# Head written out through body 2 in a new order on all engines; turn 3's taps summed on TensorE; loads in another sequence

### What is the reference?

```python
y = relu(batchnorm(conv1x1(x, 64 -> 16)))
wdyn = conv1x1(y, 16 -> 9)                              # one weight per tap and pixel
h = sum over 9 taps of shifted(x, tap) * wdyn[tap]      # reshaped to (4, 4096, 64)
h = concatenate([cls_tok, h], axis=1)                   # 4097 tokens
z = layernorm(h)
Q, K, V = xpos_rope(z @ W_Q), xpos_rope(z @ W_K), z @ W_V
h = h + ((Q K^T) * gamma ** (n - m), m <= n) V
z = layernorm(h)
gate = z @ Wg + bg; mask = one_hot(top_k(gate, 2)).sum()
h = h + sum over e of mask[e] * (gelu(z @ W1[e] + b1[e]) @ W2[e] + b2[e])
```

### What was edited?

All five lists of the head are written out in a new order, through body 2, and the loop begins at body 3 (STEADY). The nine taps of turn 3 are summed on TensorE with the identity, as those of turn 2, and copied out by ScalarE; GpSimd's additions begin with turn 4. The first tables and the rows of turn 2 are loaded ahead of the second pair's image, the rows of turn 3 ahead of the remaining tables, the rows of turn 4 ahead of the second pair's weights. The two multiplications with the tables (cosines, sines) can stand apart. The loop's own order is the same. Cut to its core:

```diff
         def pool_adds(q):
-            return (TAPS - 1) * max(q - 2, 0)
-
-        BODIES = range(-2, LAST + 2)
+            return (TAPS - 1) * max(q - 3, 0)
+
+
+        STEADY = 3
...
             weights(0)
-            sp.wait_ge(conv1_done, 2)
-            sp.dma_start(ximg[:, :], x[1]).then_inc(ld_x[2], 16)
             sp.dma_start(cos_t[:, 0:NT], tabcos[:, 0:NT]).then_inc(ld_tabs, 16)
             sp.dma_start(sin_t[:, 0:NT], tabsin[:, 0:NT]).then_inc(ld_tabs, 16)
             load_xt(2)
+            sp.wait_ge(conv1_done, 2)
+            sp.dma_start(ximg[:, :], x[1]).then_inc(ld_x[2], 16)
+            load_xt(3)
             sp.dma_start(cos_t[:, NT:], tabcos[:, NT:]).then_inc(ld_tabs, 16)
             sp.dma_start(sin_t[:, NT:], tabsin[:, NT:]).then_inc(ld_tabs, 16)
-            load_xt(3)
+            load_xt(4)
             weights(1)
...
             rsqrt(0, 1)
             rsqrt(1, 0)
+            rsqrt(0, 2)
+            adds(4, 1, 3)
             rsqrt(1, 1)
-            rsqrt(0, 2)
-            adds(3, 1, 9)
+            adds(4, 3, 6)
             rsqrt(0, 3)
-            adds(4, 1, 3)
+            adds(4, 6, 9)
+            adds(5, 1, 3)
             rsqrt(1, 2)
-            adds(4, 3, 9)
-            for f in range(1, LAST + 2):
+            adds(5, 3, 6)
+            rsqrt(0, 4)
+            adds(5, 6, 9)
+            adds(6, 1, 3)
+            rsqrt(1, 3)
+            adds(6, 3, 6)
+            rsqrt(0, 5)
+            adds(6, 6, 9)
+
+            for f in range(STEADY, LAST + 2):
...
+            def tap_out(q):
+                act.wait_ge(tap_ps, TAPS * (q - 1))
+                act.activation(h1[q % 3][:, :, :], zb[2][:, :].rearrange("p (c d) -> p c d", d=D), ACT.Copy)\
+                   .then_inc(tap_sb, 1)
+
+            relu(1, 0)
+            relu(1, 1)
             square(0, 1)
+            wd_bias(1, 0)
+            wd_bias(1, 1)
+            z_out(1)
             square(1, 0)
-            for r in range(2):
-                relu(1, r)
-            for r in range(2):
...
-            z_out(1)
+            tap_out(2)
+            qt_out(1)
+            kt_out(1)
+            square(0, 2)
+            pz_out(1)
+            z_out(2)
             f1_high(0)
             f2_high(0)
-            kt_out(1)
...
 
-            def tap_mm(lo, hi):
+            def tap_mm(q, lo, hi):
 
                 for k in range(lo, hi):
-                    pe.wait_ge(tap_mul, 6 + 2 * (k // 3) + 2)
+                    if k == 0:
+                        if q == 2:
+                            pe.wait_ge(wd_sb, 4)
+                        else:
+                            pe.wait_ge(tap_sb, q - 2)
+                    pe.wait_ge(tap_mul, 6 * (q - 1) + 2 * (k // 3) + 2)
                     pe.matmul(zb[2][:, :], ident[:, :], prod[:, k].rearrange("p c d -> p (c d)"),
                               start=k == 0, stop=k == TAPS - 1).then_inc(tap_ps, 1)
 
...
+            conv2_mm(1, 0)
+            conv2_mm(1, 1)
+            tap_mm(2, 0, 4)
             z_mm(1)
+            tap_mm(2, 4, 5)
             qk_mm(1)
-            gt_mm(0)
-            pe.wait_ge(wd_sb, 4)
-            tap_mm(0, 3)
...
+            qt_mm(1)
             kt_mm(1)
-            qt_mm(1)
-            tap_mm(3, 4)
-            score_mm(1)
-            tap_mm(4, 5)
             pe.wait_ge(h1_first, 1)
             du_mm(1)
-            tap_mm(5, 7)
+            gt_mm(0)
+            score_mm(1)
+            tap_mm(3, 0, 2)
             pz_mm(1)
-            tap_mm(7, 9)
+            tap_mm(3, 2, 3)
             at_mm(1)
+            tap_mm(3, 3, 4)
+            z_mm(2)
+            qk_mm(2)
...
             pe.wait_ge(du_used, 2)
             gate_mm(0)
             gt_mm(1)
-            z_mm(2)
+            tap_mm(3, 7, 9)
+            pe.wait_ge(f1_lo, 3)
+            f2_mm(0)
             pe.wait_ge(gate_read, 1)
             gate_mm(1)
-            f2_mm(0)
-            qk_mm(2)
-            pe.wait_ge(tap_sb, 1)
             for s in range(6):
                 w1_mm(0, s)
-                if s > 1:
-                    w2_mm(0, s - 2)
+            qt_mm(2)
+            for e in range(2):
+                w2_mm(0, e)
+            kt_mm(2)
...
-                    elif q == 3:
-                        dve.wait_ge(tap_ps, 3 * di + 3)
+                    elif q < 5:
+                        dve.wait_ge(tap_ps, TAPS * (q - 3) + 3 * di + 3)
                     else:
                         dve.wait_ge(pool_sum, pool_adds(q - 2) + 3 * di + 2)
                 at = xt[q % 2][:, :, b, di, :]
...
+            norm_mean(1, h2[0], 0)
+            norm_sub(1, h2[0], 0)
+            mul(2, 3)
             norm_scale(0, 1, ztok[1])
-            norm_scale(1, 0, z2tok)
-            for i in range(4):
-                mul(2, i)
-            dve.wait_ge(ld_tabs, 32)
-            spin(1)
-            k_fold(1)
-            q_fold(1)
             for i in range(4, 6):
                 mul(2, i)
-            f1_low(0)
-            ffn_weights()
+            for i in range(2):
+                mul(3, i)
...
+            spin_cos(1)
+            spin_sin(1)
+            mul(3, 2)
+            q_fold(1)
+            k_fold(1)
+            norm_scale(1, 0, z2tok)
+            dve.wait_ge(tap_sb, 1)
+            norm_mean(0, h1[2], 2)
+            norm_sub(0, h1[2], 2)
+            mul(3, 3)
+            norm_sum(0, 2)
             probs(1)
             states(1)
+            mul(3, 4)
+            norm_scale(0, 2, ztok[0])
+            mul(3, 5)
+            carried(1)
+            mul(4, 0)
             attended(1)
-            carried(1)
             dve.wait_ge(h2_done, 2)
-            norm_centre(1, h2[1], 1)
-            dve.wait_ge(tap_sb, 1)
-            norm_centre(0, h1[2], 2)
+            norm_mean(1, h2[1], 1)
+            norm_sub(1, h2[1], 1)
+            mul(4, 1)
+            ffn_weights()
             norm_sum(1, 1)
-            norm_sum(0, 2)
+            f1_low(0)
+            dve.wait_ge(ld_tabs, 64)
+            spin_cos(2)
+            logits(0)
+            mul(4, 2)
             dve.wait_ge(gt_ps, 1)
             norm_scale(1, 1, z2tok)
-            norm_scale(0, 2, ztok[0])
...
-            norm_centre(0, h1[0], 3)
-            mul(4, 2)
-            norm_sum(0, 3)
-            norm_sum(1, 2)
-            mul(4, 3)
+            mul(4, 4)
             norm_scale(0, 3, ztok[1])
-            mul(4, 4)
             mul(4, 5)
             mul(5, 0)
-
-            for f in range(1, LAST + 2):
+            attended(2)
+            mul(5, 1)
+            dve.wait_ge(h2_done, 3)
...
+            mul(6, 4)
+            logits(3)
+            norm_sum(0, 5)
+            probs(4)
+            states(4)
...
+
+            for f in range(STEADY, LAST + 2):
                 n, t, m = f + 1, f + 2, f + 3
 
                 def muls(q, lo, hi):
```

More of the change, by code:

```diff
@@ L244, in store_out @@
                                  o_t[:, :, :].rearrange("p (c b) d -> p b c d", b=2)[:, b]).then_inc(stored_out, 16)
-            for f in BODIES:
+            for f in range(-1, LAST + 2):
                 if is_turn(f - 1):
                     store_out(f - 1)
-                if is_turn(f + 6, 4):
+                if is_turn(f + 6):
                     load_xt(f + 6)
@@ L286, in adds @@
             def adds(q, lo, hi):
-                if is_turn(q, 3):
+                if is_turn(q):
                     for a in range(lo, hi):
@@ L430, in _ @@
-            qt_out(1)
-            pz_out(1)
-            tap_out()
             square(1, 1)
-            square(0, 2)
             f1_high(1)
-            z_out(2)
+            tap_out(3)
+            f2_out(0)
+            for s in range(3):
+                gelu(0, s)
             f2_high(1)
-            f2_out(0)
-            for s in range(6):
+            gelu(0, 3)
+            square(0, 3)
+            kt_out(2)
+            gelu(0, 4)
+            qt_out(2)
+            for s in range(5, 8):
@@ L440, in _ @@
                 gelu(0, s)
             f2_out(1)
[L442 to L445, removed]
+            pz_out(2)
+            for s in range(3):
+                gelu(1, s)
+            z_out(3)
+            for s in range(3, 6):
+                gelu(1, s)
+            square(1, 2)
             y_out(0)
-            for s in range(6):
+            for s in range(6, 10):
                 gelu(1, s)
-            pz_out(2)
-            gelu(1, 6)
@@ L451, in _ @@
-            gelu(1, 7)
-            square(1, 2)
-            square(0, 3)
-            for f in range(1, LAST + 2):
+            f1_high(2)
+            qt_out(3)
+            gelu(1, 10)
+            kt_out(3)
+            gelu(1, 11)
+            f2_high(2)
+            square(0, 4)
+            for s in range(12, 14):
+                gelu(1, s)
+            scaled(4)
+            pz_out(3)
+            for s in range(14, 16):
+                gelu(1, s)
+            f2_out(2)
+            gelu(2, 0)
@@ new lines, in _ @@
+            z_out(4)
```

(280 more changed lines are left out.)

6 lines of the change are left out of this document (1 added, 5 removed).

### What did one profiled run look like?

The page is one execution under the profiler, slowest core; times in us unless marked ns, Lnnn a source line. Parts: engine busy times, 40 slices in busy tenths (PEclk is TensorE's granted clock), DMA queues, the critical chain, the costliest instruction groups (busy, mean ns, idle before and its releaser), DMA issues.

```text
span 505.8 us, 8722 instructions
## 1 busy us (share of the span) xinstructions
PE 454.0 (90%) x3206; PEld 280.6 (55%) x3206; DVE 376.2 (74%) x735; ACT 292.2 (58%) x601; POOL 211.8 (42%) x159
## 2 busy tenths in 40 slices
PE   4589469526999999999999999999999999999996
PEld 0235257324666666666666666666666666665552
DVE  0279487758798989898989898989898976555400
ACT  2322134203767676767676767676767676765663
POOL 1010225396465656464646464646464632001000
PEclk9999856855999999999999999999999999999999
DMA  8798001010211111211111212121210101010111
GB/s 293 219 420 250 11 1 65 1 64 0 67 22 65 23 64 23 65 22 65 22 66 21 66 21 65 23 66 21 66 22 2 21 2 22 1 23 0 22 21 22
DMA packets 26326, 29.56 MB, mean 58 GB/s; under 512 B 22284, under 2 KB 22668, under 8 KB 25644
## 3 DMA queue, kind: packets, MB, share of 16 engines
q1 hardware_dynamic: 25852, 28.71, 18.2%
q10 hardware_dynamic: 432, 0.30, 0.2%
HBM read 24.22 MB, written 4.79 MB: 57 GB/s over the span
## 4 chain that ended last, share of the span: by engine, by line
PE 86%; DVE 5%; POOL 3%; DMA 2%; issue 1%; ACT 1%; SPq 0%; DVEq 0%; POOLq 0%; ACTq 0%
PE yb L658 24%; PE zb L642 14%; PE zb L643 12%; PE mb L500 5%; PE mb L541 4%; PE mb L567 4%; PE mb L518 3%; PE mb L535 3%; PE mb L623 3%; PE mb L598 3%; POOL h L278 2%; PE mb L582 2%; PE mb L607 2%; PE mb L671 1%; PE mb L691 1%
## 5 line engine op out<-in xcount | busy, mean ns | idle before, releaser
L278 POOL TENSOR_TENSOR h<-h,prod 128x512 f32<-128x512 f32 x98 | 139.2, 1420 | 121.8 <-DVE prod L885 113.0
L378 ACT ACTIVATE hid<-zb 128x512 f32<-128x512 f32 (+1 forms) x264 | 140.5, 589 | 59.6 <-PE zb L643 58.4
L658 PE MATMUL yb<-hid,w_t 128*64 128x512 f32 (+1 forms) x528 | 126.4, 600 | 0.0
L642 PE MATMUL zb<-f_t,w_hi 128*128 128x512 f32 (+1 forms) x264 | 114.1, 432 | 0.6 <-ACT hid L378 0.6
L643 PE MATMUL zb<-f_t,w_lo 128*128 128x512 f32 (+1 forms) x264 | 104.1, 394 | 0.0
L270 POOL TENSOR_TENSOR st<-st,neghalf 128x8 f32<-128x8 f32 (+1 forms) x34 | 54.4, 1602 | 106.0 <-DVE st L859 106.0
L885 DVE TENSOR_TENSOR prod<-xt,wd 128x768 f32<-128x768 f32 x96 | 92.0, 992 | 0.6 <-DMA wd<-wdd 0.6
L642 PEld LDWEIGHTS zb<-f_t,w_hi 128*128 128x128 f32 x264 | 50.7, 192 | 27.2 <-issue 15.0
L658 PEld LDWEIGHTS yb<-hid,w_t 128*64 128x64 f32 x528 | 34.7, 138 | 55.4 <-issue 48.8
L643 PEld LDWEIGHTS zb<-f_t,w_lo 128*128 128x128 f32 x264 | 51.1, 193 | 6.5
L369 ACT ACTIVATE f_t<-mb 64x512 fp32r<-64x512 f32 (+1 forms) x33 | 19.2, 581 | 33.8 <-PE mb L500 29.6
(11 more groups left out here) (119 smaller groups left out, 655.5 us busy)
## 6 DMA issues: line engine op xcount, KB each, us to landing
xt<-xs SPq DMA_DIRECT2D x16, 792.0 KB, 4.3
out<-o_t SPq DMA_DIRECT2D x32, 128.0 KB
ximg<-x SPq DMA_DIRECT2D x2, 1024.0 KB, 7.0
ximg<-x SPq DMA_DIRECT2D x1, 2048.0 KB, 8.5
cos_t<-tabcos SPq DMA_DIRECT2D x1, 1792.0 KB, 13.9
sin_t<-tabsin SPq DMA_DIRECT2D x1, 1792.0 KB, 17.5
wd<-wdd SPq DMA_DIRECT2D x8, 144.0 KB, 3.2
wdd<-wsb SPq DMA_DIRECT2D x4, 144.0 KB
```

What stands on the lines that cost most here:

```text
L278: pool.tensor_tensor(acc, prod[:, 0] if a == 1 else acc, prod[:, a], ALU.add).then_inc(pool_sum, 1)
L378: act.activation(hid[:, s % 8, 0:w], zb[h % 3][:, 0:w], ACT.Gelu).then_inc(hid_sb, 1)
L642: pe.matmul(z[:, 0:w], w1_hi[:, we], f1_t[f % 2][:, cols], start=True, stop=False)
L658: last = pe.matmul(y[D * b:D * b + D, 0:w], w2_t[:, e * D:e * D + D], hid[:, (nb * e + b) % 8, 0:w], start=False, stop=e == E - 1)
```

### How long did it take before?

| | before |
|---|---|
| time, median of 3 runs | 507.82 us (507.15 to 508.61) |
| profiled execution, its own time | 507.75 us |
| its span | 505.8 us |
| TensorE (PE) busy | 454.0 us (90%) |
| VectorE (DVE) busy | 376.2 us (74%) |
| ScalarE (ACT) busy | 292.2 us (58%) |
| GpSimd (POOL) busy | 211.8 us (42%) |
| mean granted TensorE clock | 0.944 |

### Faster or slower?

The kernel now needs 4.8% less time.

The changed kernel takes 483.30 us (median of 4 runs, 482.90 to 483.93), the kernel before 507.49 us beside it: a ratio of 0.952, 95% interval 0.9507 to 0.9532, or 24.2 us less.

A forecast was written before the change was run, and what follows sets the result against it. TensorE was taken to bound the loop, no engine the head, with VectorE the tighter limit there. A third of VectorE's 26.4 us idle time stays: 507.8 - 17.6, about 490 us, between 482 and 500 us 8 times in 10.

The forecast's parts named there:

- TensorE bounds the loop: In the loop TensorE is busy 250.00 of 250.00 us, so head savings reach the end whole if the loop starts alike.
- The longest wait of VectorE: In the head, VectorE waits 6.8 us for GpSimd's additions of turn 3; the change takes these additions off the chain.
- The nine tap matmuls: Added to TensorE in the head, about 8.6 us; they fit into its 27 us of idle time from 60 to 130 us.
- VectorE is the tighter limit: In the head from 24 to 130 us VectorE idles 26.4 us, while TensorE could give back more.
- a third of its 26.4 us of idle time stays: In the head, each turn's attention remains a chain across four engines, so about 17.6 us of VectorE's idle time come off.
- The other side: In the head, new waits and a longer low clock leave 8.6 us unhidden: about 511 us; slower by over 0.3%, chance 0.06.

### Why was the prediction right in its direction, and the step that failed?

The prediction was 490 us (482 to 500) and a gain of 17.6 us; measured were 483.3 us and 24.2 us. The time lies in the range and 6.6 us of gain were not foreseen.

The main cause: VectorE waits less in the head. Up to turn 2's output addition, where the two programs become alike, its idle time fell from 51.9 to 30.9 us and its busy time from 121.4 to 117.9 us, 24.5 us together. The new lists put the products of turns 3 and 4 early, into VectorE's waits, so that the taps are summed when the attention needs them, and they keep turn 3's sums off GpSimd, whose additions slow VectorE down. Three runs have the prices. With turn 4's last four products put back behind turn 2's attention the kernel took 490.8 us, 7.5 us more than the changed 483.3 us. With only turn 3's taps summed on GpSimd again it took 489.2 us, 5.9 us more: VectorE was busy for 5.9 us more and no less idle. With turn 3's products (and the first two of turn 4) moved behind turn 1's attention on top of that it took 498.0 us, another 8.8 us: VectorE was idle for 8.7 us more.

The first two prices were each measured on the changed kernel and the third on top of the second, so the three need not add up. From the last kernel, 498.0 us, to the one before, 507.4 us, another 9.4 us are left. They hold the place of turn 4's products, the order of TensorE's and ScalarE's lists, and the rest of VectorE's. No run separates these, so what TensorE's and ScalarE's new order gives by itself is not shown.

- "TensorE bounds the loop, so what the head saves reaches the end whole": right. From turn 2's output addition to the end the two kernels take 332.5 and 332.6 us, and that addition moved from 173.3 to 148.8 us.
- "The longest wait of VectorE, 6.8 us for GpSimd, is for turn 3's additions, and moving turn 3's taps to TensorE takes them off the chain": wrong, and this is the step that failed. The additions at 101 to 115 us were turn 4's; turn 3's had ended at 91 us with nobody waiting. The old order with only turn 3's taps on TensorE kept the 6.8 us wait and took 516.2 us, 8.8 us more than before. The wait went when turn 4's products stood earlier and its additions stood ahead of the norms' roots in GpSimd's list: with both in the old order it was gone. In the new order late products of turn 4 brought 4.0 us of it back, and GpSimd waited 9.2 us for them. Whether the additions' place in the list would have done without the products was not run. The wait was not the longest either: VectorE waits 7.4 us for a constant at the start, and 7.5 us in the changed kernel.
- "The nine tap matmuls, 8.6 us, fit into TensorE's idle time": they measured 9.3 us, spread between other work. TensorE's idle time up to turn 2's output addition fell from 46.8 to 23.5 us with them in it, and the kernel without them, its additions back on GpSimd, was slower; their own price in the new order was not measured. In one block in the old order they took 8.0 us between the scores and the states of turn 2, and the kernel lost 8.8 us.
- "VectorE is the tighter limit": half right. Six more VectorE instructions in the head, 6.1 us, cost 3.1 us.
- "VectorE's work is the same, a third of its 26.4 us of idle time stays, 17.6 us come off": this sum gave the forecast, and it does not use the wait that was put to the wrong turn, which is why the time came out near all the same. The third was a guess with no row behind it, and that it was close is luck. Counted from 24 us to turn 2's output addition and not to 130 us, idle time was 30.85 us and 10.8 us stayed, 35%, so 20.05 us came off. And the busy time was not constant: it fell by 3.5 us, and 1.0 us more of the work now stands ahead of 24 us. With turn 3's additions on GpSimd in the new order it is 123.8 us for the same instructions, 5.9 us more than in the changed kernel, and turn 2's output addition came 5.1 us later.
- "The other side, about 511 us, when nothing is won from the order and the added 8.6 us are not hidden": did not come. Its own terms make 507.8 + 8.6, about 516 us, and not 511. The old order with the tap matmuls in one block, 516.2 us, is the part of it with the matmuls.
- The sequence of the loads stood only in that other side, and shows no price: with the old sequence the changed kernel took 483.2 us, and VectorE waited 1.5 us for turn 3's rows.

Moving all products of turns 3 and 4 early in the old lists, with the additions to match, gave only 4.8 us (502.6 us). The wait for the additions went, but turn 3's additions then ran beside the small instructions of turn 0's gates, and turn 1's input to the gates came 5.6 us later. VectorE was busy there for 123.5 us up to turn 2's output addition, as in the new order with turn 3 summed on GpSimd (123.8 us, 489.2 us), but idle for 44.7 us and not 30.1 us. So early products pay in full only with the rest of the new lists around them, and where the additions meet no chain on VectorE.

### What carries over to other kernels?

Before a wait is put down to a piece of work, count which turn's piece it is: one line of the program serves all turns, and the wait that matters may belong to the next one. Then look at what stands ahead of that piece in its own engine's list: here a root that waited for its input held up additions whose first products had been ready for almost 7 us. In a head without a bounding engine, move early what feeds a slow engine (here the products ahead of GpSimd's additions), and look at which chain that engine's work will then run beside. An engine with idle time can be the cheaper place for a sum even when it bounds the rest of the kernel.

### What did the runs show of the hardware?

GpSimd's additions of two tensors stretch VectorE's instructions that read two tensors from on-chip memory: a product from 0.95 to 1.87 and 2.01 us, a scaling from 0.68 to 1.75 us, a gate comparison of 8 elements per partition from 0.17 to 0.97 us. A reduction with one input took 0.69 us beside them, its usual time. The Trainium skill, "SBUF — State Buffer", section "Who interferes with whom", says that a VectorE instruction with two SBUF inputs contends with a GpSimd instruction that reads SBUF and that one with at most one SBUF input, outside the two-port modes, does not; the trace agrees with both. It also says that a `tensor_scalar` can contend, when its operands meet the conditions of a two-port mode; here one of 8 elements took 1.17 us instead of 0.17 us beside an addition, which agrees.

The price falls on both: three additions in a row took 4.87 and 5.14 us beside such instructions. In the changed kernel three took 4.09 us from 69.27 us on, where VectorE had mostly instructions of the other kind beside them.
